# Graph attention and convolution on 8 cores: two node groups prepared inside the attention tail, the root by GpSimd's pow, and another order of the first layer's sums

## The edit

The first two of the three groups of nodes are prepared inside the tail: VectorE scales them at items 560 and 566, TensorE turns them at 565 and 571 and makes their messages at 568 and 574, ScalarE copies them one item later, and VectorE splits the messages after items 567 and 573. They use banks 0 and 1 of the ring, by the same table. For this, the reciprocal root of a chunk is taken by GpSimd with pow(var, -0.5) right behind the chunk's variance, and ScalarE's square root and VectorE's reciprocal of the first layernorm are gone. The first layer's sums run as: output group 0 over the first two thirds of the slots, output group 1 over the same, then the last third of each, then group 2 in full. The turn of the last chunk's result stands at slot 2 of the first of these, the turn of the third group at slot 6 of the second, its messages at slot 14. The cut below leaves out the declarations and unchanged conditions.

```diff
@@ -72,6 +72,13 @@
 BOUNDS_AT = (6, 12)
 BOUND_STEPS_AT = (4, 7, 13)
 DRAIN = STEPS + 16
+LAST_VALUES = 2 * STEPS + VALUES_LAG
+
+
+SCALES_AT = (560, 566)
+TURNS_AT = (565, 571)
+MESSAGES_AT = (568, 574)
+SPLITS_AT = (567, 573)
 
 CHUNK_GROUPS = 2 * CHUNK_STEPS // GROUP_ITEMS
 JOINT_GROUPS = HALVES // GROUP_ITEMS
...
@@ -181,6 +188,8 @@
 MAX_STAYS = (2.0, 1.5, 1.9, 1.5, 1.6, 1.5, 2.7, 1.5)
 TAIL_STAYS = 4.6
 TURN_STAYS = 2.0
+NODES_STAY = 2.5
+MESSAGES_STAY = 4.5
 SHIFT_STAYS = 6.0
 
 
...
@@ -196,9 +205,12 @@
               if turned_in(g) is not None]
     comes += [(8 * g + 3.0, ("result", result_in(g)), TURN_STAYS) for g in range(GROUPS_OF_ITEMS)
               if result_in(g) is not None]
+    comes += [(TURNS_AT[j] - 0.5, ("nodes", j), NODES_STAY) for j in range(2)]
+    comes += [(MESSAGES_AT[j] - 0.5, ("messages", j), MESSAGES_STAY) for j in range(2)]
     for at, op, stays in sorted(comes):
 
-        bank = min(range(5 if op == ("result", NC - 1) else 0, WORK), key=lambda b: free[b][0])
+        bank = min(range(2) if op[0] in ("nodes", "messages") else range(5 if op == ("result", NC - 1) else 0, WORK),
+                   key=lambda b: free[b][0])
         held[op] = bank, free[bank][1]
         free[bank] = max(at, free[bank][0]) + stays, op
     return held
...
@@ -377,6 +391,12 @@
 
         def shift_bank(k):
             return pW[0:H, MISC if k == 0 else HELD["shift", k][0], 0:C]
+
+        def nodes_bank(j):
+            return pW[:, HELD["nodes", j][0] if j < 2 else 4, :]
+
+        def messages_bank(l, j):
+            return pW[:, HELD["messages", j][0], :] if l == 0 and j < 2 else pM
 
         def result_bank(c):
             return pW[:, HELD["result", c][0], :]
...
@@ -609,6 +629,10 @@
                     pe.wait_ge(max_done, i + 1)
                 elif before == "max":
                     pe.wait_ge(max_done, AHEAD + i + 1)
+                elif before == "nodes":
+                    pe.wait_ge(ht_done, i + 1)
+                elif before == "messages":
+                    pe.wait_ge(m3_done, i + 1)
                 elif before == "exp":
                     pe.wait_ge(exp_done, i + 1)
                 elif before == "shift":
...
@@ -750,6 +774,10 @@
                     exponent_b(u - LAG_TAIL)
                 if u - LAG_TAIL == TAIL - 1:
                     second_mask(TAIL - 1)
+                if u in TURNS_AT:
+                    turn_nodes(TURNS_AT.index(u))
+                if u in MESSAGES_AT:
+                    messages(0, MESSAGES_AT.index(u))
                 if u % GROUP_ITEMS == 4:
                     turns(u // GROUP_ITEMS)
 
...
@@ -762,12 +790,15 @@
 
             def messages(l, j):
 
+                if l == 0 and j < 2:
+                    wait_bank("messages", j)
+                else:
+                    pe.wait_ge(m3_done, l * GROUPS + j)
                 pe.wait_ge(ht_done, l * GROUPS + j + 1)
-                pe.wait_ge(m3_done, l * GROUPS + j)
                 pe.wait_ge(scaled, l + 1)
                 apart(pe)
                 for i in range(CT):
-                    last = mm(pM[0:P, 128 * i:128 * i + 128], HT[:, C * j + P * i:C * j + P * i + P],
+                    last = mm(messages_bank(l, j)[0:P, 128 * i:128 * i + 128], HT[:, C * j + P * i:C * j + P * i + P],
                               WD[:, LAYERS + l, :], start=True, stop=True)
                 last.then_inc(mp_full, 1)
 
...
@@ -786,23 +817,26 @@
 
             def turn_nodes(j):
 
+                if j < 2:
+                    wait_bank("nodes", j)
                 pe.wait_ge(x1_done, j + 1 if j < 2 else GROUPS + 1)
                 apart(pe)
-                bank = pW[:, (0, 1, 4)[j], :]
+                bank = nodes_bank(j)
                 for i in range(CT):
                     last = nc.tensor.transpose(bank[:, P * i:P * i + P],
                                                X[:, (CT * j + i) * 2 * F:(CT * j + i + 1) * 2 * F], id_p)
                 last.then_inc(xt_full, 1)
 
             def between(l, j, s):
-                if l == 0 and j == 0:
-                    if s == 2:
-                        messages(0, 1)
-                    if s == 10:
-                        turn_nodes(2)
-                    if s == 18:
-                        messages(0, 2)
-                if j >= 1 and s == 10:
+                if l == 0 and j == 0 and s == 2:
+                    turn_result(NC - 1)
+                if l == 0 and j == 1 and s == 6:
+                    turn_nodes(2)
+                if l == 0 and j == 1 and s == 14:
+                    messages(0, 2)
+                if l == 0 and j == 1 and s == 40:
+                    messages(1, 0)
+                if j >= 1 and s == 10 and (l, j) != (0, 1):
                     if l + 1 < LAYERS:
                         messages(l + 1, j - 1)
                     else:
...
@@ -817,33 +851,37 @@
             def convolutions():
                 pe.wait_ge(at_done, PIECES)
                 apart(pe)
-                turn_nodes(0)
-                turn_nodes(1)
-
-                pe.wait_ge(result_placed, NC)
-                apart(pe)
-                messages(0, 0)
-                for l in range(LAYERS):
+
+                for j, start, stop in ((0, 0, 2 * GROUP), (1, 0, 2 * GROUP), (0, 2 * GROUP, T), (1, 2 * GROUP, T),
+                                       (2, 0, T)):
+                    sum_messages(0, j, PARTS * start, PARTS * stop)
+                for l in range(1, LAYERS):
                     for j in range(GROUPS):
-                        bank = pAcc[:, (l * GROUPS + j) % 2, :]
-                        pe.wait_ge(ht_done, l * GROUPS + j + (2 if l or j == 2 else 1))
+                        sum_messages(l, j, 0, SLOTS)
+                turn_back(GROUPS - 1)
+
+            def sum_messages(l, j, start, stop):
+
+                bank = pAcc[:, (l * GROUPS + j) % 2, :]
+                if start == 0:
+                    pe.wait_ge(ht_done, l * GROUPS + j + (2 if l or j == 2 else 1))
+                    apart(pe)
+                for s in range(start, stop):
+                    between(l, j, s)
+                    t, a = s // PARTS, s % PARTS
+                    if j == 0 and s % (PARTS * GROUP) == 0:
+                        pe.wait_ge(m3_done, l * GROUPS + t // GROUP + 1)
                         apart(pe)
-                        for s in range(SLOTS):
-                            between(l, j, s)
-                            t, a = s // PARTS, s % PARTS
-                            if j == 0 and s % (PARTS * GROUP) == 0:
-                                pe.wait_ge(m3_done, l * GROUPS + t // GROUP + 1)
-                                apart(pe)
-                            tile = t // 2 + HALF * (t % 2)
-                            for h in range(2):
-                                last = mm(bank[F * h:F * h + F, 0:C], M3[:, l % 2, t, a, :],
-                                          AT[:, tile, N // 2 * h + C * j:N // 2 * h + C * j + C].bitcast(FP8),
-                                          start=(s == 0), stop=(s == SLOTS - 1), skip_group_check=True)
-                            if s == 0:
-                                mm(bank[:, 0:C], WD[:, l, :], HT[:, C * j:C * j + C], start=False, stop=False,
-                                   skip_group_check=True)
-                        last.then_inc(acc_full, 1)
-                turn_back(GROUPS - 1)
+                    tile = t // 2 + HALF * (t % 2)
+                    for h in range(2):
+                        last = mm(bank[F * h:F * h + F, 0:C], M3[:, l % 2, t, a, :],
+                                  AT[:, tile, N // 2 * h + C * j:N // 2 * h + C * j + C].bitcast(FP8),
+                                  start=(s == 0), stop=(s == SLOTS - 1), skip_group_check=True)
+                    if s == 0:
+                        mm(bank[:, 0:C], WD[:, l, :], HT[:, C * j:C * j + C], start=False, stop=False,
+                           skip_group_check=True)
+                if stop == SLOTS:
+                    last.then_inc(acc_full, 1)
 
             warm()
             pe.wait_ge(w_in, 16)
...
@@ -1063,6 +1101,10 @@
                 relu_b(u)
                 if u % GROUP_ITEMS == 4:
                     reciprocal_in_group(u // GROUP_ITEMS)
+                if u in SCALES_AT:
+                    scale_nodes(SCALES_AT.index(u), True)
+                if u in SPLITS_AT:
+                    split_messages(0, SPLITS_AT.index(u))
                 if u in SUMS_AT:
                     sum_nodes(SUMS_AT.index(u))
                 if u in SQUARE_SUMS_AT:
...
@@ -1127,16 +1169,10 @@
                 if i == 6:
                     v.tensor_scalar(var[:, q], var[:, q], 1.0 / F, EPS, ALU.mult, ALU.add).then_inc(ln1, 1)
 
-            def invert_std(late):
-
-                dve.wait_ge(std_done, late + 1)
-                q = slice(CT * (NC - 1), T) if late else slice(0, CT * (NC - 1))
-                v.reciprocal(rstd[:, q], std[:, q]).then_inc(rstd_done, 1)
-
```

(66 more changed lines are left out.)

## The computation

```python
# attention, per head: scores, mask by adjacency, leaky relu, softmax, values
scores = jnp.einsum('hbnd,hbdm->hbnm', f_self, f_other)
masked = a_h * scores
masked = jnp.where(masked >= 0, masked, 0.2 * masked)
masked = masked / jnp.sqrt(jnp.float32(ATT))
masked = masked + jnp.where(a_h == 0, jnp.float32(-1000000000.0), jnp.float32(0.0))
attn = jax.nn.softmax(masked, axis=-1)
node_features = jnp.einsum('bhnm,bhmo->bhno', attn, feats)
node_features = jax.nn.relu(node_features + bias)
...
x = _layernorm(x + node_features)          # (x - mean) / sqrt(var + 1e-5)
...
def _graph_conv(X, A, Wm, Ws, b):
    M = jnp.einsum('bnc,oc->bno', X, Wm)
    M = jnp.matmul(A, M)
    return M + jnp.einsum('bnc,oc->bno', X, Ws) + b
H = jax.nn.relu(_graph_conv(X, A, Wm0, Ws0, b0))
H = jax.nn.relu(_graph_conv(H, A, Wm1, Ws1, b1))
H = _graph_conv(H, A, Wm2, Ws2, b2)
x = _layernorm(x + H)
```

## Where the time went without the edit

| | before |
|---|---|
| time, median of 3 runs | 748.11 us (747.8 to 748.53) |
| profiled execution | 747.55 us, span of its slowest core 745.6 us |
| spans of the cores | 740.5 to 745.6 us |
| PE busy | 694.6 us (93%) |
| DVE busy | 601.6 us (81%) |
| ACT busy | 471.8 us (63%) |
| POOL busy | 253.3 us (34%) |
| exponential, L1295 ACT, mean | 595 ns |
| maximum with 0 and mask, L988 DVE, mean | 702 ns |
| sum over the adjacency, L839 PE, mean | 375 ns, x864 in 95.5 us |
| values, L689 PE, mean | 600 ns, x1152 in 152.0 us |

### Its profile

The page is one execution under the profiler, slowest core; times in us unless marked ns, Lnnn a source line. Parts: engine busy times, 40 slices in busy tenths (PEclk is TensorE's granted clock), DMA queues, the critical chain, the costliest instruction groups (busy, mean ns, idle before and its releaser), DMA issues.

```text
span 745.6 us, 13025 instructions; the slowest of 8 cores (740.5 to 745.6 us)
## 1 busy us (share of the span) xinstructions
PE 694.6 (93%) x4604; PEld 288.3 (39%) x4604; DVE 601.6 (81%) x1479; ACT 471.8 (63%) x924; POOL 253.3 (34%) x274
## 2 busy tenths in 40 slices
PE   7798789999999999999999999999898989999994
PEld 3453224333334334343333433344222234555542
DVE  5997898999999999999999999999978983120034
ACT  4001107999889989899899998899667772101000
POOL 2123213453435634374343743454544500000000
PEclk8555556999999999999999999999969999999997
DMA  9554344566454537545365545423133000000001
GB/s 204 155 135 108 81 117 126 137 158 179 126 144 137 138 106 183 142 126 146 104 172 153 137 137 144 126 67 84 40 109 84 25 0 2 1 1 1 2 15 27
DMA packets 32570, 76.08 MB, mean 102 GB/s; under 512 B 13994, under 2 KB 14378, under 8 KB 32506
## 3 DMA queue, kind: packets, MB, share of 16 engines
q1 hardware_dynamic: 32506, 75.27, 38.3%
HBM read 74.45 MB, written 0.77 MB: 101 GB/s over the span
## 4 chain that ended last, share of the span: by engine, by line
PE 76%; DVE 16%; ACT 4%; issue 3%; POOL 0%; DVEq 0%; POOLq 0%
PE pW L689 17%; PE pW L839 12%; PE pW L678 12%; PE pW L646 11%; PE pW L653 9%; DVE pW L940 5%; DVE pW L951 4%; DVE pW L988 4%; PE pW L600 3%; PE pW L519 3%; ACT E L1295 2%; PE pW L591 2%; PE pW L770 1%; PE pW L843 1%; DVE FS L897 1%
## 5 line engine op out<-in xcount | busy, mean ns | idle before, releaser
L1295 ACT ACTIVATE E<-pW 125x500 f32<-125x500 f32 x576 | 301.9, 595 | 30.2 <-PE pW L678 28.0
L951 DVE CUSTOM_DVE_ANT_0 pW<-pW,M 125x500 f32<-125x500 f32 x456 | 300.1, 699 | 12.8 <-PE pW L600 11.8
L646 PE MATMUL pW<-FS,FO 49*125 49x500 f16 x576 | 208.1, 418 | 4.0 <-DVE SH L978 2.2
L988 DVE SCALAR_TENSOR_TENSOR pW<-pW,MT 125x500 f32<-125x500 f32 x291 | 196.9, 702 | 8.9 <-PE pW L646 7.1
L678 PE MATMUL pW<-FQ,FO 49*125 49x500 f16 x576 | 187.1, 406 | 8.7 <-DVE pW L988 2.6
L1287 ACT ACTIVATE pW<-pW 125x500 f32<-125x500 f32 x285 | 161.9, 588 | 44.8 <-PE pW L646 42.6
L600 PE MATMUL pW<-FO,FS 49*125 49x500 f16 x456 | 174.1, 402 | 2.1 <-ACT ON L1280 2.0
L1450 POOL TENSOR_SCALAR M<-A 125x1000 bf16<-125x1000 f32 x72 | 73.7, 1023 | 282.7 <-PE pW L653 164.1
L653 PE MATMUL pW<-MT,ident 64*125 64x500 bf16 (+1 forms) x570 | 156.7, 381 | 0.0
L689 PE MATMUL pW<-E,VA 125*17 125x500 f32 x1152 | 152.0, 600 | 2.3 <-ACT OT L1334 2.1
L646 PEld LDWEIGHTS pW<-FS,FO 49*125 49x125 f16 x576 | 72.9, 134 | 143.2 <-issue 78.5
(11 more groups left out here) (115 smaller groups left out, 309.3 us busy)
## 6 DMA issues: line engine op xcount, KB each, us to landing
A<-in_adj SPq DMA_DIRECT2D x72, 437.5 KB
AT<-in_adj_turned SPq DMA_DIRECT2D x72, 437.5 KB
A<-in_adj SPq DMA_DIRECT2D x72, 50.8 KB
AT<-in_adj_turned SPq DMA_DIRECT2D x72, 50.8 KB
E<-in_x_turned SPq DMA_DIRECT2D x3, 250.0 KB, 5.0
X<-in_x SPq DMA_DIRECT2D x2, 375.0 KB
out<-H SPq DMA_DIRECT2D x6, 125.0 KB
WA<-in_layer_weights SPq DMA_DIRECT2D x4, 96.0 KB, 6.8
```

The source lines that it names most:

```text
L646: mm(bank_b(u)[0:P, 0:C], FO[rows_of(h), h // 2, P * i:P * i + P], FS[rows_of(h), h // 2, C * k:C * k + C], start=True, stop=True).then_in ...
L951: v.tensor_tensor_reduce(pu, pu, M16[:, p % M_RING, C * a:C * a + C], 1.0, NEG, ALU.add, ALU.max, cm[:, p // NJ % 2, h, 1 + at:2 + at]).th ...
L988: v.scalar_tensor_tensor(out=pu, in0=pu, scalar=0.0, op0=ALU.max, in1=MT[:, e % RING, i % 2, :], op1=ALU.add).then_inc(relu_done, 1)
L1295: nc.scalar.activation(place_e(u), bank_b(u)[0:P, 0:C], ACT.Exp, scale=0.2 / SCORE_SCALE ** 2).then_inc(exp_done, 1)
```

## Expected

VectorE and TensorE together were taken to bound the tail. A tail about 6.6 us longer (work some 2.5, waits 4) against 6.0 us gained left +0.6 us, so 748.6 us, range 745.3 to 751.0 us.

## Timing with the edit

Change in run time: +0.45%.

The changed kernel takes 750.41 us (median of 8 runs), the kernel before 747.79 us in the same comparison: ratio 1.0045, 95% interval 1.0031 to 1.0059, so it is slower by 0.3 to 0.6%. The time lies inside the forecast range, 1.8 us above the forecast of 748.6, but the likeliest case given was no change.

A forecast was written before the change was run, and what follows sets the result against it.

The forecast's parts named there:

- the likeliest case given: Whole kernel: the same time as before, forecast 748.6 us, chance 0.36 against 0.32 each for faster and slower.
- What limits the tail: In the tail's last ten microseconds: VectorE and TensorE bind together, both busy 95% of the time, ScalarE 79%.
- What leaves the chain behind the tail: From the last value products to the first sum: 5.62 us, less 0.67, plus about 1.1 of messages, 6.0 us gained.
- The last chunk's finish, its root on GpSimd and the third group's messages: In the first layer's sums: these should hide behind the 32 slots of each of two groups.
- The table load: Load for the square root: moves to the last layer, where ScalarE idles; no size given.
- The added work: In the tail: 3.4 us on TensorE and 2.7 us on VectorE, costing some 2.5 us at 95% busy.
- VectorE's waits at the splits: In the tail: in-order VectorE waits at each split for messages, exponential and copy, 1.5 to 2.5 us each, 4 in all.
- what a wait does to TensorE's clock: In the tail: the prediction gave no term for TensorE's clock after a wait.
- The case held up as the strongest for a faster kernel: In the tail: waits overlap with value products due anyway, tail grows only 3.5 us, kernel 745.6 us; faster had chance 0.32.

## Afterwards

### Why the prediction was wrong

The prediction took the change as a trade, some 6.0 us off the chain behind the tail against some 6.6 us more of tail, and gave no change as the likeliest case. The measured outcome is slower by 0.45% (750.41 against 747.79 us). The main cause of the loss is that VectorE, which works in order, waits ahead of the two message splits inside the tail (3.5 us), and that TensorE, idle for 2.08 us behind the first of these waits, then runs at half its clock (3.0 us). With the same work and these waits brought down to 0.5 us or less (the splits three and two items later, the second group in banks of its own) the kernel took 744.15 us, ratio 0.9947 (0.9929 to 0.9965).

- **What limits the tail: right.** Both VectorE and TensorE were taken to be at their limit, 95% busy. With the waits at the splits gone the added work still lengthened the tail, from 14.3 us to 17.8.
- **What leaves the chain behind the tail: right, 6.0 us.** From the end of the last value products to the first sum there were 5.6 us, and now there are none; what follows the first sum fell from 127.5 to 127.1 us (medians of the cores): 5.6 + 0.4 = 6.0. On two of the eight cores before the change more left: there the granted clock stood at 0.50 just behind the chain, and what follows the first sum took 129.1 us. The last chunk's finish, its root on GpSimd and the third group's messages did hide behind the sums. GpSimd's pow takes 1.01 us for that chunk (125x4) and releases VectorE at 632.37, while the turn that needs it stands at 635.03. The table load of 1.28 us went to 716.07, where ScalarE is idle, and cost nothing.
- **The added work: 1.0 us more than forecast.** 2.5 us were given, 3.5 measured (17.8 us of tail in the kernel with the late splits and banks of their own, less 14.3), some leftover waits of 0.4 to 0.8 us included.
- **VectorE's waits at the splits: right in mechanism and about in size.** They were put at 1.5 to 2.5 us each, 4 us in all; they are 2.02 and 2.65. In time they are worth 3.5 us: from the value products issued at item 560 to the first sum, 21.27 us with the waits kept and the clock held up, less 17.75 without them. Work and waits come to 7.0 us where the prediction had 6.6 (its terms, 2.5 and 4, make 6.5).
- **The step that failed: what a wait does to TensorE's clock.** The sum had no term for it. VectorE's wait was carried on to TensorE, which was busy 0.22 us out of 2.3, and behind that the granted clock stood at 0.50: value products 1.87 us instead of 1.03, and again at the tail's end, sixteen of them in 3.44 us on the slowest core. With 13 useless matmuls in TensorE's idle time at the two splits, and the other work as it was, the clock stayed at 1.00 on all cores and that stretch fell from 24.24 to 21.27 us. That is 3.0 us. So 3.5 (work) + 3.5 (waits) + 3.0 (clock) = 10.0 us more tail against 6.0 us gained; the forecast of 6.6 against 6.0 lacks mainly the clock, 3.0 of the 3.4 us.
- **The case held up as the strongest for a faster kernel** was that the splits' waits overlap with value products, for 745.6 us. They did not: when VectorE waited, the next batch of value products stood, in TensorE's order, behind the exponent product of item 568, which needed VectorE. The inputs of that batch, the exponentials of items 560 to 563, had ended by 605.5 us, well before the idle time from 608.2 to 610.3; a kernel with the batch put ahead of that exponent product was not run. In order on both engines, the wait of one is the wait of the other.

In the tail, where the clock fell follows TensorE's idle time and not the work: with the splits moved three and two items later and banks of their own no core lost it, with the splits moved alone, which left TensorE one wait of 1.62 us, four cores of eight did. The Trainium skill, "TensorE: Matmul & The Clock Gate", Part 1, says that the array runs at 1.2 GHz after idling and at 2.4 GHz after sustained work; the trace agrees in the stretch from 610.30 to 612.00, at 0.50 right behind the wait. By that rule the waits had to be priced twice, once as time lost and once as slower matmuls after them, and the second price is the 3.0 us.

Of what stays open: from its last 150 us the changed kernel should be 3.9 us slower (medians of the cores), and the medians differ by 2.6, the ratio by 0.31 to 0.59%, or 2.3 to 4.4 us. The kernel with late splits and banks of their own should be 2.6 us faster and its interval says 2.6 to 5.3. The clock also moves in the 600 us ahead of the tail, on different cores in different runs, and that part was not taken apart. Nor was it tried which of the two splits costs more.

### What to carry to other kernels

Work moved into a stage that two engines already fill pays only for the idle time that it finds there: with the waits at the splits and for the bank brought down, preparing two groups inside the tail was worth 0.5 us over preparing them right behind it (17.75 against 18.27 us from the value products issued at item 560 to the first sum), while with the splits placed as in the change, two to three items too early, it cost 6.0 (24.24 against 18.27). An instruction that needs a hand-round through two other engines belongs in an in-order stream as late as its reader allows, not behind the item before it; the profile gives the distance, here messages 1.1, an exponential 0.6 and a cast 0.6 us, three to four maxima of 0.64. And when the wait is moved, look for who else is released by the same instruction: with the splits moved alone, VectorE's 2.02 us were gone, and TensorE waited 1.62 us for the bank that the split frees.

### What the hardware showed beyond what was expected

- A short idle time can be enough to halve TensorE's clock in the middle of dense work: 2.08 us did it on all eight cores. An idle time of 1.62 us, equal on all eight cores, did it on four and not on the four others, so what decides is not the length alone. The same page of the Trainium skill, "TensorE: Matmul & The Clock Gate", Part 1, tells of runs of one kernel that meet the gate differently; the four and four cores agree with that.
- In the kernel before, TensorE was busy for only 2.90 of the 5.6 us behind the tail, in pieces with waits of up to 1.50 us. Six cores kept their clock at 1.00 after it; on two it fell, 0.6 us after the first sum, and these took 129.1 instead of 127.5 us from the first sum to the end. So the chain that the change removes was followed by a low clock too, worth 1.6 us on two cores, and a stretch with such waits that keeps the clock on one core is no sign that it does on the next. The windows of core 0, one of the two (window, length, busy time of PE, PEld, DVE, ACT and POOL with counts, granted clock, DMA share, GB/s):

```profile
606.90:612.40 5.50, 2.90 (x20) 2.29 (x20) 4.31 (x11) 2.98 (x7) 0.00 (x0) 1.00 0.00 0
...
613.00:616.50 3.50, 3.50 (x11) 1.63 (x10) 2.31 (x8) 0.20 (x1) 0.00 (x0) 0.51 0.03 5
```

- Thirteen useless matmuls made the way from the value products issued at item 560 to the first sum 3.0 us shorter. They stood where TensorE sat idle, and kept the clock.
- GpSimd's pow on 125x4 values takes 1.01 to 1.04 us, next to 0.21 us of ScalarE's square root and 0.18 of VectorE's reciprocal for the same shape, with a table load of 1.28 us in front of the first root. TensorE's turns of the nodes waited for none of the six pows.
